# Second weight matrices of a 64-expert layer loaded from SyncE's queue instead of GpSimd's

**Trace summary.** One profiled execution on the slowest core, in us unless ns is written; L12 is line 12 of the kernel. 1 busy time (PEld: TensorE's weight loads), 2 busy tenths in 40 slices (PEclk: granted clock), 3 DMA queues, 4 the chain that ended last, 5 costly groups with the idle time before them and its releaser, 6 DMA issues.

```text
span 934.6 us, 14009 instructions
## 1 busy us (share of the span) xinstructions
PE 764.5 (82%) x5194; PEld 540.1 (58%) x5194; DVE 485.9 (52%) x1173; ACT 159.4 (17%) x351; POOL 196.8 (21%) x211
## 2 busy tenths in 40 slices
PE   2466867998999869999988978787788799878891
PEld 1354656887888639999765655544434354444450
DVE  7536888847557551111344456599586633222223
ACT  0311311322400003322100111111100022111110
POOL 3000000000000012222323745372200233222205
PEclk9987978999999889999869999899987999999995
DMA  3340100000000066998551546464246499999923
GB/s 108 92 157 1 52 1 1 2 1 2 1 2 1 7 219 211 327 322 299 133 220 50 138 108 166 127 179 139 85 176 259 123 380 413 409 411 409 408 101 85
DMA packets 84543, 147.80 MB, mean 158 GB/s; under 512 B 11001, under 2 KB 57681, under 8 KB 84468
## 3 DMA queue, kind: packets, MB, share of 16 engines
q1 hardware_dynamic: 58372, 86.43, 26.9%
q0 software_dynamic: 17792, 52.99, 17.2%
q10 hardware_dynamic: 8304, 7.39, 2.3%
HBM read 127.45 MB, written 19.31 MB: 157 GB/s over the span
## 4 chain that ended last, share of the span: by engine, by line
PE 54%; DVE 19%; DMA 13%; issue 3%; POOL 1%; DVEq 1%; ACT 1%; POOLq 0%; ACTq 0%; SPq 0%
DMA big<-xn_rows,spots 11%; PE ps L1161 6%; PE ps L1308 5%; PE ps L1175 5%; PE ps L981 5%; PE ps L1007 4%; PE ps L855 4%; DVE arena L1686 3%; PE ps L1431 3%; PE ps L1454 3%; PE ps L811 2%; PE ps L966 2%; PE ps L954 2%; DVE arena L2436 2%; DVE ya L1686 2%
## 5 line engine op out<-in xcount | busy, mean ns | idle before, releaser
L697 POOL DMA_INDIRECT big<-xn_rows,spots x46 | 45.1, 980 | 497.1 <-DVE spots L2093 386.6
L1007 PE MATMUL ps<-big 125*128 125x144 bf16 x825 | 93.6, 241 | 13.9 <-issue 7.1
L1686 DVE TENSOR_TENSOR arena<-arena,ps 125x400 f32 x110 | 58.0, 527 | 79.3 <-PE ps L1009 63.7
L1007 PEld LDWEIGHTS ps<-big 125*128 125x128 bf16 x825 | 83.8, 106 | 19.4 <-DVE big L1686 9.0
L1009 PE MATMUL ps<-big 125*128 125x64 bf16 x825 | 91.5, 204 | 0.0
L1308 PE MATMUL ps<-arena,kept 125*128 125x512 bf16 (+1 forms) x315 | 73.9, 391 | 16.8 <-DVE arena L2436 15.1
L1009 PEld LDWEIGHTS ps<-big 125*128 125x128 bf16 x825 | 81.4, 104 | 7.1 <-issue 4.3
L811 PE MATMUL ps<-zerob 128*128 128x512 bf16 x322 | 82.1, 414 | 0.9 <-DVE ends L2253 0.9
L1686 DVE TENSOR_TENSOR big<-ps,b1cols 128x512 f32<-128x512 f32 x32 | 22.1, 692 | 110.6 <-PE ps L1440 110.6
L2436 DVE TENSOR_TENSOR_SCAN arena<-arena,ps 128x512 f32<-128x512 bf16 (+1 forms) x41 | 51.6, 1258 | 43.1 <-PE ps L1324 36.1
L1308 PEld LDWEIGHTS ps<-arena,kept 125*128 125x128 bf16 x315 | 30.5, 102 | 55.0 <-DVE arena L2436 18.1
(11 more groups left out here) (385 smaller groups left out, 1216.5 us busy)
## 6 DMA issues: line engine op xcount, KB each, us to landing
arena<-in_L_ffn_W_dram SPq DMA_DIRECT2D x45, 1024.0 KB, 9.2
arena<-in_L_ffn_W_dram POOLq DMA_DIRECT2D x31, 1024.0 KB, 16.4
rtab<-arena SPq DMA_DIRECT2D x40, 256.0 KB, 3.9
arena<-new_node SPq DMA_DIRECT2D x40, 128.0 KB, 3.3
rows<-in_L_ffn_W_dram SPq DMA_DIRECT2D x4, 1024.0 KB
turned<-in_L_ffn_W_dram SPq DMA_DIRECT2D x4, 1024.0 KB, 16.8
ys<-big ACTq DMA_DIRECT2D x32, 128.0 KB, 7.2
mixw<-in_L_ffn_W_dram POOLq DMA_DIRECT2D x3, 1024.0 KB, 26.9
```

What stands on the lines that cost most here:

```text
L1007: pe.matmul(psflat[:, at:at + K2 * WIN], ohs[:, s, u, t * TP:t * TP + 128], pieces[:, 0:K2 * WIN], start=first and t % 2 == 0, stop=False, ...
L1686: return v.tensor_tensor(out, p, q, op)
```

**Old kernel.**

- measured time, median of 3: 934.55 us (934.41 to 937.58)
- time of the profiled execution: 936.65 us, its span 934.6 us
- TensorE busy: 764.5 us (82%)
- VectorE busy: 485.9 us (52%)
- waits for gathered rows on the chain that ended last: 11% of the span
- queue of SyncE (q1): 86.43 MB, 26.9% of 16 engines
- queue of GpSimd (q0): 52.99 MB, 17.2%
- queue of ScalarE (q10): 7.39 MB, 2.3%

**Reference program.**

```
def _L1_ffn_ref(x, Wr, br, W1, b1, W2, b2):      # here x is (1, 625, 256)
    logits = xf @ Wr + br                        # W1: (64, 256, 512), W2: (64, 512, 256), f32
    topk_logits, topk_idx = jax.lax.top_k(logits, 2)
    gates = jax.nn.softmax(topk_logits, axis=1)
    combine = zeros((T, 64)).at[arange(T)[:, None], topk_idx].add(gates)
    for e in range(64):
        h = relu(xf @ W1[e] + b1[e])
        y = h @ W2[e] + b2[e]
        out = out + combine[:, e:e + 1] * y
```

**Change tried.** From step 7 on, the second matrices are issued by SyncE, each behind the first matrices of its step and with the same wait as before for its half of the slot. GpSimd issues the gathers alone. TensorE's program, and with it the multiplications with zeros that keep it running elsewhere, is not in the diff.

```diff
@@ SyncE
             for s in range(RING, E1 // 2):
                 sp.wait_ge(s_h, s - RING + 1)
                 sp.dma_start(ew[s % RING][0], w1v[s]).then_inc(ew1_loaded[s % RING], 16)
+                sp.wait_ge(s_y, s - RING + 1)
+                sp.dma_start(ew[s % RING][1], w2v[s]).then_inc(ew2_more[s % RING], 16)
@@ GpSimd
-            w2v = a["L1_ffn_W2"].rearrange("(s e) (p c) d -> s p e (c d)", e=2, c=4)
             pool.wait_ge(xn_stored, 32)
             pool.wait_ge(spots_out, 2)
             for s in range(E1 // 2):
                 if s >= 4:
                     pool.wait_ge(s_xT, s - 3)
                 gather_rows(xe[s % 4], 1, s, xe_loaded[s % 4])
-                if s < RING:
-                    continue
-                pool.wait_ge(s_y, s - RING + 1)
-                pool.dma_start(ew[s % RING][1], w2v[s]).then_inc(ew2_more[s % RING], 16)
```

**Effect.** Run time went down by 1.1%.

The changed kernel takes 925.39 us (924.63 to 926.11), against 935.16 us beside it: a ratio of 0.9893, 95% interval 0.9862 to 0.9924. The predicted time was 922.5 us.

What follows compares the result with a forecast made beforehand. The layer becomes bound by DMA: weights end at 893 us, plus 2.6 us lost at the start, plus 1.96 us for the last product, 897.6 instead of 909.7 us; so 934.5 - 12 = 922.5 us, range 917 to 929.

Steps and rivals of the forecast that it cites:

- the layer is bound by the DMA engines once TensorE keeps up: 64-expert layer: with gathers landing in time, TensorE follows the weights and the DMA engines bound the layer, weights ending at 893 us.
- SyncE's queue alone fills them: Weights from step 7 on: one queue is enough, as SyncE's moved 386 GB/s; at 350 the end would be 943 us.
- gathers would land in about 7.2 us: Gathers alone in GpSimd's queue: land about like the 128 KB result stores, 7.2 us, less than their three to four steps' lead.
- TensorE is held by rows although its weights are there: Kernel before: a gather takes 22.25 us behind second matrices in GpSimd's queue, so TensorE comes 17 us behind the last weights.
- The end of the layer: After the last weights at 895.6 us, the last product follows with 1.96 us, ending at 897.6 instead of 909.7 us.
- The loss of 2.6 us at the start: SyncE's order makes next first matrices wait for a product one step later, losing about one 1 MB load, 2.6 us.

**Why the prediction was right, and which of its steps were not.**

The main cause of the gain: before, the weights of a step came in two queues, first matrices in SyncE's and second matrices with the gathers in GpSimd's. The two shared the DMA engines evenly (9.65 and 9.75 MB in 50 us), whatever TensorE needed next. The queue with the gathers had 12% more to bring and set the pace, 6.20 us a step, while the first matrices ran ahead. Besides, the gathers stood behind second matrices in that queue and took 18.7 us to land. TensorE ended 15 us behind the last weights. With all weights in one queue in the order of use, and the gathers alone in another (5.7 us to land), the pace is 5.75 us, TensorE follows the weights and ends 5 us behind them. The layer, from its first product to its last, fell from 170.0 to 161.7 us, and the time to 0.9893 (0.9862 to 0.9924) of what it was, 925.39 us. What shows it: with the gathers moved ahead but the weights left in two queues, the steps still took 6.18 us and the ratio was 0.9952 (0.9931 to 0.9974); with everything put into GpSimd's queue instead, the weights in the order of use and the gathers ahead, the steps took 5.73 us and the ratio was 0.9902 (0.9871 to 0.9932); with the two kinds of matrices merely exchanged between the queues it was 0.9997.

The Trainium skill, page "DMA: Bandwidth & Descriptors", section "Queues, rings and completion order", says that each DMA engine takes turns between the queues that have work, a packet at a time. By that rule, two full queues of like packets get equal shares, and the trace of before agrees with its 9.65 and 9.75 MB.

Point by point:

- That the layer is bound by the DMA engines once TensorE keeps up, and that SyncE's queue alone fills them: right. From 757 to 780 us they moved 411 GB/s with all weights in one queue, where two had given 407 GB/s.
- That gathers would land in about 7.2 us: right in kind, they took 5.7 us.
- "TensorE is held by rows although its weights are there", the gather standing behind "second matrices that are needed only much later": this step failed. The matrices just ahead of a gather are needed only about a step after its rows. With the second matrices left in GpSimd's queue and the gathers moved four places ahead of them, TensorE waited some 1.5 us at each product with second matrices for these; the pace stayed at 6.18 us and the time fell only to 0.9952 (0.9931 to 0.9974), 932.19 us. The rows' delay was about half of the matter by the time, and two thirds by the layer (5.6 of 8.3 us, one profile each); the rest was that queue's share of the engines. The one change ends both at once, so it is partly luck that the forecast held: what the forecast gave as the cause, taken away alone, left 932.19 us, outside its range of 917 to 929 us. And a gather may well be slow: in the kernel with all in GpSimd's queue it took 16.5 us, hidden by its lead.
- The end of the layer, taken as one product of 1.96 us behind the last weights: mis-sized. The first matrices of the last step landed only at 891.7 us, 2.5 us ahead of the last weights. Behind them come a first product, the second product of the step before, the turning, 1.29 us for rectifying, and the last product, to 899.3 us. That is 7.6 us, or 5.1 us behind the last weights (894.2 us) instead of 2.0 us. Of the 12.1 us forecast for the layer (909.7 - 897.6) 8.3 us came, and 3.1 of the missing 3.8 us lie here.
- The loss of 2.6 us at the start, from SyncE's order: a loss is seen, its cause is not shown. In the layer's first 20 us the engines moved 242 GB/s after and 281 GB/s before, 0.78 MB less, which at 407 GB/s is 1.9 us. The last weights landed 156.6 us into the layer (894.2 us), against 155.1 us before (894.8 us, and not 893 us as the forecast had it). But with the first matrices issued a step earlier, which takes that wait away, the engines moved only 255 GB/s in those 20 us, and the last weights landed 157.1 us into the layer (897.5 us). Part of it can be the first product, as the first loads wait for it; it took 3.42 us after and 1.95 us before: its granted clock was 0.55, near the lower level of 1.2 GHz, where it had been 1.00, the upper one. TensorE had idled 3.54 us for the first gather ahead of it, against 1.89 us before. With the first matrices a step earlier, the first two products were slow as well, 2.98 and 3.08 us.

The predicted 922.5 us was 3 us too low, mostly by the end of the layer. In the profiled pair, 2.1 of the 10.4 us came from an earlier start of the layer, in a stretch where the programs are alike. This is not credited to the change; that the time came as near as 3 us, with 3.8 us missing in the layer, may owe something to it.

**What to carry to other kernels.**

Here two queues that loaded what one step needs together shared the engines by what each had queued (9.65 and 9.75 MB) and not by what was needed next, and the one with more bytes per step set the pace while the other ran ahead. Look for this where two queues feed one step, try such loads in one queue in the order of use, and count what the last step still has to do behind its last loads. A long landing time in a full queue is no proof of its own: move that transfer ahead alone before it is blamed for all.

**What the runs showed of the hardware that was not expected.**

Issuing a load from SyncE got slow while many loads were on their way. In the changed kernel, the issues took 0.37 to 0.50 us up to 778 us; from there on they took between 1.5 and 4.1 us, as this part of the chain shows:

```profile
840.30 3.65 SPq L654
843.99 2.49 SPq L652
846.53 3.33 SPq L654
849.91 2.51 SPq L652
```

A pair of them, 5.9 to 6.2 us here, goes at about the pace of a step. A load took 20.1 us to land and one was issued about every 2.9 us, so some seven were on their way, an estimate from these two numbers. It cost nothing here, as the engines stayed at 407 to 411 GB/s. Before, with 14 us to landing, SyncE's issues all took 0.37 us. GpSimd's did not slow down: in the kernel with everything in its queue, where a load took 24 to 26 us to land, each issue took 0.71 to 0.77 us.
